# The fused mixture stage: order of the TensorE products, choices half a step ahead, tails blanked from one queue

### What is the reference?

```python
y = _layernorm(x)                                  # 8192 tokens x 256
scores = softmax(y @ Wg.T)                         # 16 experts
wk, idx = top_k(scores, 2)                         # two choices for each token
h = u_silu_g(einsum('td,edh->teh', y, W1))         # u * silu(g), 128 wide
z = einsum('te,teh,ehd->td', cw, h, W2)            # cw: wk at the two choices, else 0
ys = u_silu_g(y @ Ws1) @ Ws2                       # shared expert, 256 wide inside
x = x + tanh(g_ffn) * (z + ys)
```

### Which lines change?

On TensorE `hidden` is split: its first half now runs before `rank` and `down`, its second half after `score`. On VectorE `choose` and `gaps` of the next step move to the end of a step, and the second `multiply` and both `low_aT` of a step move to the start of the next one; `place` comes before `weigh`. In the last step `rank`, `place` and `tails` come first. GpSimd's `low_weights` waits for `low_aT` of the step before in place of the choices. SyncE blanks all 16 tails.

```diff
                 sp.wait_ge(tails_ready, 1)
-                blank_tails(nc, sp, nc.sync, c, c.rows1, 1, range(E // 2), c.blanked1)
+                blank_tails(nc, sp, nc.sync, c, c.rows1, 1, range(E), c.blanked1)
...
                 def low_weights(e):
                     pool.wait_ge(w_hi, e + 1)
-                    pool.wait_ge(masked, e + 1)
+                    wait(pool, aT_lo, 2 * e)
...
-                def hidden(G):
+                def hidden(G, n):
                     r = G % 2
-                    for n in range(2):
...
-                for G in range(STEPS + 1):
+                for G in range(STEPS):
                     if G + 1 < STEPS:
                         transpose_y(G + 1)
+                    if G == STEPS - 1:
+                        rank(G)
+                    hidden(G, 0)
+                    if G < STEPS - 1:
+                        rank(G)
                     if G >= 1:
                         down(G - 1)
-                    if G < STEPS:
-                        rank(G)
-                        hidden(G)
                     if G + 1 < STEPS:
                         score(G + 1)
+                    hidden(G, 1)
+                down(STEPS - 1)
...
                     high_aT(G, 1)
-                act.wait_ge(tails_ready, 1)
-                blank_tails(nc, act, nc.scalar, c, c.rows1, 1, range(E // 2, E), c.blanked1)
...
                     link(V.reciprocal(total[:, :], total[:, :]))
-                    wait(v, scattered[G % NX], 64 * (G // NX))
                     tail = tail_of(G)
...
                 def place(G):
+                    wait(v, scattered[G % NX], 64 * (G // NX))
                     v.wait_ge(ranked, G + 1)
...
                 low_yT(0)
+                choose(0)
+                gaps(0)
                 for G in range(STEPS):
-                    choose(G)
-                    gaps(G)
+                    if G == STEPS - 1:
+                        place(G)
+                        tails()
+                    if G >= 1:
+                        multiply(G - 1, 1)
+                        low_aT(G - 1, 0)
+                        low_aT(G - 1, 1)
+                    if G + 1 < STEPS:
+                        low_yT(G + 1)
+                    multiply(G, 0)
+                    if G < STEPS - 1:
+                        place(G)
+                    weigh(G)
                     if G >= 1:
                         add_x1(G - 1)
                     if G + 1 < STEPS:
-                        low_yT(G + 1)
-                    multiply(G, 0)
-                    weigh(G)
-                    place(G)
-                    if G == STEPS - 1:
-                        tails()
-                    multiply(G, 1)
-                    low_aT(G, 0)
-                    low_aT(G, 1)
+                        choose(G + 1)
+                        gaps(G + 1)
+                multiply(STEPS - 1, 1)
+                low_aT(STEPS - 1, 0)
+                low_aT(STEPS - 1, 1)
                 v.wait_ge(consts, 11)
                 tables()
```

More of the change, by code:

```diff
@@ L989, in score @@
                     last.then_inc(l_done, 1)
-                def hidden(G):
+                def hidden(G, n):
                     r = G % 2
-                    for n in range(2):
[L994 to L1001, removed]
+                    for half_, first, done in ((0, HS + n * P, g_done), (1, n * P, u_done)):
+                        j = 4 * G + 2 * n + half_
+                        if j >= 3:
+                            taken = silu_done if (j - 3) % 2 == 0 else a_done
+                            pe.wait_ge(taken, (j - 3) // 2 + 1)
+                        products(nc, ps_h[j % 3][:, :], [
+                            (ws1[0][:, k, first:first + P], ws1[1][:, k, first:first + P],
+                             yT[r][0][:, k, :], yT[r][1][:, k, :]) for k in range(DC)]).then_inc(done, 1)
                 def rank(G):
```

### What does the profiler show before the change?

One profiled execution on the slowest core, in us unless ns is written; L12 is line 12 of the kernel. 1 busy time (PEld: TensorE's weight loads), 2 busy tenths in 40 slices (PEclk: granted clock), 3 DMA queues, 4 the chain that ended last, 5 costly groups with the idle time before them and its releaser, 6 DMA issues. The chain is left out here.

```text
span 1132.6 us, 22372 instructions
## 1 busy us (share of the span) xinstructions
PE 948.1 (84%) x6728; PEld 885.2 (78%) x6729; DVE 807.1 (71%) x1837; ACT 480.7 (42%) x970; POOL 470.6 (42%) x495
## 2 busy tenths in 40 slices
PE   3569999999999999995899999992768875778873
PEld 2469999999999999985788888881768775677773
DVE  5778988888888888885577778773445664456653
ACT  3345555555555555542644445420323331233321
POOL 6233434343434343432244444441245555155554
PEclk9999999999999999998688889886789999799996
DMA  7612222222212222212344444325897882766650
GB/s 212 219 46 62 74 63 72 61 72 61 70 55 70 57 58 56 70 57 86 115 141 140 144 149 149 142 77 195 272 348 234 254 282 108 227 204 204 214 183 17
DMA packets 108097, 150.65 MB, mean 133 GB/s; under 512 B 21622, under 2 KB 72186, under 8 KB 108032
## 3 DMA queue, kind: packets, MB, share of 16 engines
q1 hardware_dynamic: 91520, 105.48, 31.3%
q0 software_dynamic: 15360, 42.24, 9.8%
q10 hardware_dynamic: 1152, 2.11, 0.6%
HBM read 90.19 MB, written 65.90 MB: 138 GB/s over the span
## 5 line engine op out<-in xcount | busy, mean ns | idle before, releaser
L549 POOL TENSOR_TENSOR prob<-prob,row_sum 128x616 f32<-128x616 f32 x64 | 78.0, 1219 | 147.9 <-DVE row_sum L739 147.9
L75 PE MATMUL ps_h<-w_flat,eyT_hi 128*128 x320 | 99.2, 310 | 33.2 <-DVE eyT_lo L1472 32.4
L1354 POOL DMA_INDIRECT rows_scratch<-prow x80 | 78.9, 986 | 105.0 <-DVE prow L1490 87.4
L1354 POOL DMA_INDIRECT out<-prow x80 | 78.9, 986 | 83.1 <-DVE prow L1490 61.8
L1447 ACT ACTIVATE eyT_hi<-ps_ey 128x512 fp32r<-128x512 f32 x80 | 48.2, 602 | 149.0 <-PE ps_ey L1376 113.0
L1490 DVE TENSOR_TENSOR prow<-ps_z,prow 128x512 f32<-128x512 f32 x80 | 54.8, 685 | 59.5 <-PE ps_z L77 46.8
L1376 PE MATMUL ps_ey<-ident,prow 128*128 128x128 f32 x320 | 52.0, 288 | 51.7 <-DMA prow<-rows_scratch 43.5
L1472 DVE TENSOR_TENSOR eyT_lo<-ps_ey,eyT_hi 128x512 fp32r<-128x512 f32 x80 | 54.9, 687 | 54.7 <-ACT eyT_hi L1447 48.0
L75 PEld LDWEIGHTS ps_h<-w_flat,eyT_hi 128*128 128x128 f32 x320 | 62.8, 196 | 39.7 <-issue 39.6
L224 POOL TENSOR_TENSOR xT_lo<-xT_raw,xT_hi 128x512 fp32r<-128x512 f32 x32 | 41.2, 1287 | 121.8 <-ACT ctxb_hi L190 121.7
L76 PE MATMUL ps_h<-w_flat,eyT_hi 128*128 x320 | 91.7, 286 | 0.0
(11 more groups left out here) (232 smaller groups left out, 3494.5 us busy)
## 6 DMA issues: line engine op xcount, KB each, us to landing
prow<-rows_scratch SPq DMA_DIRECT2D x160, 258.0 KB
xs<-in_x SPq DMA_DIRECT2D x16, 512.0 KB, 4.0
xT_raw<-in_xT SPq DMA_DIRECT2D x32, 256.0 KB, 3.8
x_tok<-in_x SPq DMA_DIRECT2D x32, 256.0 KB, 2.9
x_scratch<-x_tok SPq DMA_DIRECT2D x32, 256.0 KB, 3.1
row<-x_scratch SPq DMA_DIRECT2D x16, 512.0 KB, 3.9
rows_scratch<-blank SPq DMA_DIRECT2D x26, 258.0 KB, 2.9
w_raw<-in_W SPq DMA_DIRECT2D x16, 256.0 KB
```

Source lines behind the costliest of these rows:

```text
L75: nc.tensor.matmul(out, lh, rh, start=start and n == 0, stop=False)
L549: nc.gpsimd.tensor_tensor(pr, pr, row_sum[i][:, :].unsqueeze(2).broadcast_to((P, H, CK)), ALU.mult).then_inc(normed, 1)
L1354: pool.indirect_dma_start(dram, bass.IndirectOffsetOnAxis(target, 0), row[u][:, i, 0:columns], None, bounds_check=bound, oob_is_err=False) ...
```

### What were the times without the change?

| what | value |
|---|---|
| median of 3 runs | 1137.99 us (1134.2 to 1138.24) |
| profiled execution, its own time | 1134.42 us |
| its span | 1132.6 us, mean granted clock 0.93 |
| TensorE busy | 948.1 us (84%) |
| VectorE busy | 807.1 us (71%) |
| ScalarE, GpSimd busy | 480.7 us, 470.6 us (42% each) |
| `mix`, first products to last output product | about 545 us to 773 us |
| `passes`, first transpose | 796.43 us |

### What happened to the run time?

Change in run time: -2.6%.

| what | before | after |
|---|---|---|
| median | 1134.16 us (10 runs, 1130.9 to 1138.24) | 1104.82 us (10 runs, 1102.13 to 1107.5) |
| ratio to before | | 0.9739, 95% interval 0.9719 to 0.9758 |
| span of the traced execution | 1132.6 us | 1100.1 us |
| `mix`, first transpose to the table's product | 539.63 to 773.65: 234.0 us | 536.64 to 744.58: 207.9 us |
| from there to the first transpose of `passes` | 22.8 us | 18.6 us |

The kernel is 29.3 us faster by the medians. Of the 32.5 us between the two traced spans, `mix` has 26.1 us and the gap behind it 4.2 us; the attention, which the change does not touch, came out 3.0 us shorter and `passes` 0.7 us longer.

What follows compares the result with a forecast made beforehand. TensorE was taken to bound the mixture stage. Gains of 9 us (standstill), 10 us (clock) and 3 us (end of stage), less 2 us (last step), summed to 20 us, giving 1118 us, range 1105 to 1132 us.

Steps and rivals of the forecast that it cites:

- the clock's term: Mixture stage steps: parting logits from transposes wins back half of the granted clock's loss, 15 x 0.65 = 10 us.
- The standstill itself: Mixture stage steps: TensorE's 0.6 us hole before each logits product closes, 15 x 0.6 = 9 us gained.
- VectorE as the next limit: Mixture stage steps: VectorE has 11.4 us of work in each, so a step under about 12 us is out of reach.
- The end of the stage: End of mixture stage: blanks start some 9 us earlier, 3 us gained; last step's count waits for choices, 2 us lost.
- Blanking from one queue: End of mixture stage: one queue issues the 16 blanks in about 16 us, ending about when the last scatters do.
- The strongest way to a slower kernel: Mixture steps: clock still falls after logits, slowing first-layer products; 22 us lost against 12 gained, about 1148 us; slower 0.07.

### Why was the prediction wrong?

The forecast was 1118 us, with 1105 to 1132 us as the range; the kernel took 1104.82 us against 1134.16 before, just under the range and a gain of 29 us where 20 were summed. The main cause of the gain: in the steps of the mixture stage (16 in all; the first logits behind the start still wait) TensorE no longer stands still for 0.6 us ahead of the router's logits, and with that the granted clock no longer falls behind them. A step went from 13.82 to 11.96 us, and the stage from 234.0 to 207.9 us.

The step of the prediction that failed is the clock's term, "I expect half of the clock's loss back" (10 us), with its reason, that the change parts the logits from the transposes. All of the loss came back: before, the clock fell in 13 of 14 steps, at 1.3 us each (13.82 against 12.52 us); after, in none of 13. That is 15 x 1.3 = 19.5 us at most where 10 were entered. And parting was not the reason. With the transposes moved back to right behind the logits, and no standstill, the kernel took 1103.26 us at a granted clock of 1.00. With the standstill put back (0.8 us) and the two left parted, the clock fell in 4 of 8 steps and the kernel took 1113.35 us. Over all seven traces the clock fell in 35 of 45 steps with a standstill next to the logits or the transposes and in none of 49 without one. So the standstill was booked at its own 0.6 us, where in the kernel before it cost 0.6 plus 1.3. The half in the forecast was a guess between all and nothing, and no row stood behind it.

The Trainium skill, in "TensorE: Matmul & The Clock Gate", Part 1, says that the engine's clock is gated by how busy it has lately been, half when idle and full when busy. The traces agree on the two levels (products 0.43 or 0.23 us apart); here standstills of 0.46 to 0.81 us next to short products came ahead of the falls.

The other steps, one by one:

- The standstill itself: 15 x 0.6 = 9 us expected. A step wholly at the full clock went from 12.52 to 11.96 us, so 0.56 x 15 = 8 us. It closed because the output product now lies between count and logits, as forecast.
- VectorE as the next limit, "under about 12 us is out of reach": borne out but for the start. Two early steps took 11.45 us and a third 11.80 us, the later ones about 11.96 us, in which VectorE waits only 0.45 us. The work behind it was read high: 11.4 us came from a stretch of 20 us that is no whole number of steps, and VectorE is busy for 10.97 us in a step of 13.82 us before and for 10.72 us in one of 11.96 us after, so that the bound fits this well is in part luck. Reading the counts earlier in the kernel before gave a step of 13.67 us, as the wait came up again behind the transposes; with the weights made later as well it was 12.7 us on average, as the wait stayed in 9 of 14 steps.
- The end of the stage, 3 us gained and 2 us given back: the traces show 4.2 us less idle time ahead of the next stage, and 2.08 us of waiting for the choices in the last step, behind which the clock falls once. That the last scatters no longer queue behind the blanks fits the traces: from the end of the last scatter's issue to the first row load of `passes` it is 8.5 to 8.7 us in the three kernels with the new end and 13.0 to 13.7 us in the four with the old one. With both edits at the end undone the kernel took 1101.35 us, 0.9721 (0.9664 to 0.9778) of its before, against 0.9739 (0.9719 to 0.9758): in the time no difference is to be seen. Blanking from one queue was mis-sized (10.94 us for 16, not 16 us): the 8.13 us for 8 were taken while a second queue issued 8 more. So the issue of the blanks did not end with that of the last scatters, but 9 us earlier.
- The strongest way to a slower kernel, the clock falling onto the first layer's products behind the logits, did not come: in the 13 steps counted the clock did not fall.

What stays open: why a standstill brings the clock down in nearly every step of one kernel (13 of 14, 14 of 14) and in half the steps of another (4 of 8, 4 of 9). Waits of the same 0.81 us ahead of the same products were followed by a fall in one step and by none in the step before it, and what tells the two apart is not tested here.

### What carries over to other kernels?

Where the granted clock of a stretch is under 1.00, look at what stands next to TensorE's short waits: a wait of half a microsecond beside narrow products can cost three times its length (here 1.9 us for 0.6), so price it by a step at the full clock, not by its idle time. To tell a wait from an order of products as the cause, put each back alone; a run in which a wait only moves elsewhere decides nothing. And as a closed wait hands the limit to the next engine, read that engine's work in a step first, over a whole step: here VectorE's 10.97 us of work came out as a step of 11.96 us.

### What did the runs show of the hardware?

- A standstill of 0.46 to 0.81 us next to 1.8 to 2.6 us of short products was followed by a fall of the granted clock in 35 of 45 steps; the same short products without it never were, in 13 steps of the kernel after and 13 with the transposes moved. With the standstill put back one step with a fall had a mean clock of 0.77 and took 14.67 us; the step before it, with the same standstill and no fall, had 1.00 and 12.48 us. A standstill of 0.35 us behind the count's 0.4 us of short products was never followed by a fall.
- One queue alone issued 16 blanks of 258 KB in 10.94 us, 0.7 us each; two queues at once had taken 8.13 and 8.70 us for 8 each, over 1.0 us for each one, so the second queue shortened the issue of all 16 only to some 9.3 us (767.76 to 777.05). Sharing is not all of it: with the end of the stage as before the change, SyncE's queue took 4.78 us for its 8 and ScalarE's then 9.30 us for its own, with under 1 us of overlap.
